# Moving taps, a lane tile, a norm and the order of the last outputs between engines in an eight-core vision tower

### Which function is being tuned?

```python
h = tok(x)                                  # gray, two 3x3 filters, abs, sum
h = h + attn0(layernorm(h))                 # 16 heads, random features, causal
h = h + ffn0(layernorm(h))                  # fp8-quantized linear layer
h = h + attn1(layernorm(h))                 # below
h = h + moe(layernorm(h))                   # 8 experts, top 2
...
def attn1(x):                               # 16 heads of 16
    q, k, v = x @ Wq.T, x @ Wk.T, x @ Wv.T
    beta = sigmoid(x @ Wb.T)
    q, k, v = (silu(short_conv(t, w)) for each)      # y += xp[:, k:k+L] * w[:, k], 4 taps
    q, k = l2norm(q), l2norm(k)
    # delta rule over the tokens t, state S per head
    v_new = (v_t - k_t @ S) * b_t;  S = S + outer(k_t, v_new);  o_t = q_t @ S
    o = o * rsqrt(mean(o * o) + EPS) * o_norm_w
    return o @ Wo.T
```

### What does the change do?

In `front`, for image 3 alone, ACT multiplies the convolution's last tap (index 3) straight from PSUM into `yc`, ahead of its copy into `raw`; DVE then does three taps for each third of the channels where it did four. `sums_out(1)` on DVE and `norm(1)` on ACT move from the start of `delta_rule` to the end of `front`. The identity matrix that the first substitution starts from was set in PSUM by two memsets on DVE; now ACT copies it from a tile that POOL sets anyway, after ACT's squares of image 2. Image 0's inverse is copied out by ACT after score group 16, where it was 14, and the pieces W, V and T of image 0 stand one score group, or one substitution slot on DVE, later. Two of the fillers `y1` become `y4`, beside the turnings of lanes (L2, L3); `v3` comes one scan step earlier. In `LAST`, image 0's projection (P0, a0, l0), the turnings K and R and the normings n and q stand in another order.

```diff
 def last_conv(r):
     dve.wait_ge(s_raw, at(p, r + 1, 3, **CREDIT))
     parts = (2 * r, 2 * r + 1)
-    for o in parts:
-        last = nc.vector.tensor_scalar(yc[:, o, :], raw[:, o, 3:T + 3], cwh[:, o, 3:4], None, ALU.mult)
-    last.then_inc(s_tap, 1)
     for k in range(3):
-        dve.wait_ge(s_tap, 3 * (p + r) + k + 1)
+        if k:
+            dve.wait_ge(s_tap, 3 * p + 2 * r + k)
...
     beta_out()
+    path.sums_out(dve, 1)
     for r in range(3):
         last_silu(r)
...
     if r == 0 and d:
         sc.wait_ge(s_yc, at(e, 1))
+    if b == NB:
+        for j in range(2):
+            A(yc[:, 2 * r + j, :], pf[:, r % 2, j * T:(j + 1) * T], ACT.Copy,
+              scale=cwh[:, 2 * r + j, 3:4])
     A(raw[:, 2 * r:2 * r + 2, 3:T + 3], pf[:, r % 2, :].rearrange("p (o t) -> p o t", o=2),
       ACT.Copy).then_inc(s_raw, 1)
...
+    path.norm(sc, 1)
     path.k_tokens(sc, 1)
...
-FIRST_PE = {23: [("W", 0)], 25: [("V", 0)], 27: [("T", 0)], 30: [("W", 1)],
+FIRST_PE = {24: [("W", 0)], 26: [("V", 0)], 28: [("T", 0)], 30: [("W", 1)],
             31: [("V", 1), ("z", 4), ("T", 1), ("z", 2)]}
-FIRST_ACT = {23: [("w", 0)], 25: [("v", 0)], 27: [("t", 0)], 30: [("w", 1)], 31: [("v", 1), ("t", 1)]}
-FIRST_DVE = {43: ("w", 0), 46: ("v", 0), 51: ("w", 1), 53: ("v", 1)}
+FIRST_ACT = {24: [("w", 0)], 26: [("v", 0)], 28: [("t", 0)], 30: [("w", 1)], 31: [("v", 1), ("t", 1)]}
+FIRST_DVE = {44: ("w", 0), 47: ("v", 0), 51: ("w", 1), 53: ("v", 1)}
...
-BESIDE = ("y1,y1,y1,L2 b2 y1,L3 b3 y1,y1,W20 W21,W22 W23,V20 V21 w2,V22 V23 W30,v2 W31 W32,T2 W33 V30,t2 w3 V31 V32 V33,v3 T3 O04 t3",
+BESIDE = ("y1,y1,y1,L2 b2 y4,L3 b3 y4,y1,W20 W21,W22 W23,V20 V21 w2,V22 V23 W30,v2 W31 W32,T2 W33 V30,t2 w3 V31 V32 V33 v3,T3 O04 t3",
...
-LAST = "m0 O24 O20 O21 O22 O23 e2 P0 a0 K2 O34 O30 O31 O32 O33 n2 q2 e3 l0 K3 R2 X0 r2 x0 n3 q3 R3 r3"
+LAST = "m0 O24 P0 O20 a0 O21 O22 O23 e2 O34 O30 K2 O31 O32 O33 n2 l0 e3 q2 R2 K3 X0 n3 r2 x0 q3 R3 r3"
...
     if n == 0:
-        eng.wait_ge(s_one, 2)
+        eng.wait_ge(s_one, 1)
...
-path.sums_out(dve, 1)
-nc.vector.memset(in_psum[0], 0.0).then_inc(s_one, 1)
-dve.wait_ge(s_one, 1)
-nc.vector.memset(in_psum[0][:, 0:CH * CH:CH + 1], 1.0).then_inc(s_one, 1)
 path.weights(dve, 1)
...
-path.norm(sc, 1)
 path.squares(sc, 2, sq)
+sc.wait_ge(s_eye, 2)
+A(in_psum[0], one[:, :, :].rearrange("p s t -> p (s t)"), ACT.Copy).then_inc(s_one, 1)
 path.one_head_scalar(sc, 2, k_head[2])
...
-if m == 14:
+if m == 16:
     y_out(0)
```

### What did one profiled run look like?

One profiled execution on the slowest core, in us unless ns is written; L12 is line 12 of the kernel. 1 busy time (PEld: TensorE's weight loads), 2 busy tenths in 40 slices (PEclk: granted clock), 3 DMA queues, 4 the chain that ended last, 5 costly groups with the idle time before them and its releaser, 6 DMA issues. The chain is left out here.

```text
span 591.9 us, 9461 instructions; the slowest of 8 cores (581.4 to 591.9 us)
## 1 busy us (share of the span) xinstructions
PE 522.0 (88%) x3862; PEld 409.0 (69%) x3862; DVE 350.5 (59%) x774; ACT 197.2 (33%) x310; POOL 170.7 (29%) x196
## 2 busy tenths in 40 slices
PE   9999977989998878787958888998995999999997
PEld 7776645656665646555746788677764888888885
DVE  6143587655598647938799989844455433334422
ACT  0024312612351252243655875061123222222221
POOL 0110100114422711231547889980000210201000
PEclk9998699989999988997968979969998899999999
DMA  5702000200000000000134634002600100000000
GB/s 147 182 0 56 2 0 1 56 1 19 1 2 1 19 0 2 19 0 1 55 47 96 112 73 108 1 2 83 204 1 2 35 1 18 19 18 2 19 0 18
DMA packets 43836, 21.02 MB, mean 36 GB/s; under 512 B 30591, under 2 KB 42385, under 8 KB 43793
## 3 DMA queue, kind: packets, MB, share of 16 engines
q1 hardware_dynamic: 43572, 20.36, 13.6%
q10 hardware_dynamic: 221, 0.06, 0.1%
HBM read 15.17 MB, written 5.24 MB: 34 GB/s over the span
## 5 line engine op out<-in xcount | busy, mean ns | idle before, releaser
L54 POOL TENSOR_TENSOR idle_pool<-idle_pool 1x1 f32<-1x1 f32 x14 | 4.8, 342 | 204.3 <-DVE ln_mv L784 202.6
L2281 PE MATMUL m_pH<-lanes_then_lead_in,head_then_expert_weights 128*128 128x256 f32 x256 | 62.9, 390 | 0.0
L2290 PE MATMUL m_pY<-head_then_expert_weights,m_hid 128*128 128x256 f32 x256 | 60.3, 379 | 0.0
L2185 DVE SCALAR_TENSOR_TENSOR m_acc<-m_pY,m_gate,m_acc 128x256 f32<-128x256 f32 x56 | 24.5, 479 | 59.7 <-PE m_pY L2290 59.7
L2226 ACT ACTIVATE m_hid<-m_pH,m_bi 128x256 f32<-128x256 f32 x64 | 26.8, 470 | 82.7 <-PE m_pH L2281 82.7
L2281 PEld LDWEIGHTS m_pH<-lanes_then_lead_in,head_then_expert_weights 128*128 128x128 f32 x256 | 48.8, 195 | 7.7 <-issue 1.3
L2290 PEld LDWEIGHTS m_pY<-head_then_expert_weights,m_hid 128*128 128x128 f32 x256 | 48.4, 190 | 6.5
L818 DVE TENSOR_TENSOR att<-p_ab,causal 128x768 f32<-128x768 f32 x32 | 30.4, 951 | 27.0 <-PE p_ab L1200 26.8
L1598 POOL TENSOR_TENSOR d_qk_causal<-d_qk_causal,causal 128x512 f32<-128x512 f32 x32 | 39.4, 1287 | 0.0
L1200 PE MATMUL p_ab<-feats 64*128 64x256 f32 (+1 forms) x256 | 30.3, 356 | 7.1 <-DVE att L818 7.1
L1200 PEld LDWEIGHTS p_ab<-feats 64*128 64x128 f32 x256 | 22.5, 190 | 18.2 <-DVE att L818 9.4
(11 more groups left out here) (292 smaller groups left out, 1086.2 us busy)
## 6 DMA issues: line engine op xcount, KB each, us to landing
head_then_expert_weights<-in_w_in SPq DMA_DIRECT2D x1, 2048.0 KB, 10.5
head_then_expert_weights<-in_w_dn SPq DMA_DIRECT2D x1, 2048.0 KB, 16.3
xin<-in_x SPq DMA_DIRECT2D x12, 132.0 KB
xin<-in_x SPq DMA_DIRECT2D x24, 65.0 KB
scr_lanes_k<-d_kk_of_chunks SPq DMA_DIRECT2D x3, 512.0 KB, 4.1
scr_h<-h SPq DMA_DIRECT2D x4, 256.0 KB, 2.2
lanes_then_lead_in<-scr_lanes_k SPq DMA_DIRECT2D x8, 128.0 KB, 3.5
d_squares<-scr_lanes_k SPq DMA_DIRECT2D x8, 128.0 KB, 3.5
```

The source lines that it names most:

```text
L2185: last = nc.vector.scalar_tensor_tensor(acc[:, t, :], pY[e % 2][:, t, :], gate[parity][:, t, e:e + 1], (acc if e else h3[parity])[:, t, :] ...
L2281: last = mm(pH[e % 2][:, f, :], wi[:, e, c, f * P:(f + 1) * P], xT[parity][:, c, :], start=(c == 0), stop=(c == CT - 1))
L2290: last = mm(pY[e % 2][:, t, :], hid[:, e % 2, c, t * P:(t + 1) * P], wd[:, e, c, :], start=(c == 0), stop=(c == CT - 1))
```

### What were the times without the change?

| what | value |
|---|---|
| median of 3 runs | 593.01 us (591.09 to 593.48) |
| the profiled execution's own time | 593.72 us |
| its span on the slowest core (all cores: 581.4 to 591.9) | 591.9 us |
| PE busy | 522.0 us, 88% |
| DVE busy | 350.5 us, 59% |
| ACT busy | 197.2 us, 33% |
| POOL busy | 170.7 us, 29% |
| 310 to 330 us of the span: DVE busy, PE's granted clock | 19.03 us, 0.89 |
| 330 to 350 us | 18.22 us, 0.83 |
| 350 to 370 us | 18.01 us, 1.00 |
| 370 to 390 us | 16.26 us, 0.90 |
| 390 to 410 us | 8.59 us, 0.84 |
| 410 to 430 us | 8.08 us, 1.00 |
| 450 to 465 us (15 us) | 4.79 us, 0.66 |

### What was expected?

DVE's substitutions were taken to set the pace until about 388 us, then PE and DVE in turn in the scan, then the outputs. 593.0 - 0.5 (moved work) - 0.4 (W) - 1.5 (clock), about 590.5 us; range 586.5 to 594.0.

### Faster or slower?

Change in run time: -0.5%.

The changed kernel took 589.89 us (588.57 to 591.66, 7 runs) where the kernel before took 593.01 (591.09 to 594.30, 7 runs): ratio 0.995, 95% interval 0.993 to 0.9971. In a later series, beside the kernel before again, it took 589.90 us where that took 593.66, ratio 0.9933 (0.9909 to 0.9957). Executions in which one die's clock was disturbed are left out throughout this document; of the run with the moved work put back only two were left.

The account below looks back on a forecast made before the run.

Parts of the forecast that it names:

- the term of the moved work: Front and first substitution: 3 us on paper comes off DVE, mostly replaced by waiting for image 0's lanes; 0.3 to 0.7 us gained.
- the last outputs: Tail of outputs: no gain, as P0 already hid image 2's merging and image 3's turning K3 now stands behind R2.
- The clock: Scan: four fillers beside the turnings keep PE busy; if the clock holds, two or three steps return 1.2 us each; 1.5 us taken.
- W of image 0 later: Substitutions: W of image 0 one slot later shortens DVE's wait for it, 0.4 us.
- VectorE's wait for ScalarE's norm: Work taken off DVE: most of a microsecond of waiting for ACT's norm, counted within the 3 us on paper.
- image 3's turning would start 1.5 us later: Tail of outputs: K3 starts 1.5 us later behind R2, part of the strongest case for the other side, 596.2 us.

### Why was the prediction right, and where it was off?

The time came out 0.6 us under the forecast of 590.5 us (its terms add up to 590.6) and inside the range. That it came so near is partly luck: the term of the moved work was too small, the last outputs cost what was put at nothing, the step of v3 that makes up for them was left out of the sum, and the slots and the moved work, summed apart, remove the same wait. The ratio of 0.995 lies on the line between faster by over 0.5% and within 0.5%, which were given 0.42 and 0.50.

**The main cause.** The gain of 3.1 us is mainly that of two parts, which added up where both were tried on one chip. The longer fillers beside the lane turnings keep TensorE at 2.4 GHz: with them alone, the scan from the turning of image 2's lanes to the second pair of images took 26.8 us on all eight cores, granted clock 1.00, where it took 26.7 to 30.4 with a clock of 1.00 on the short ones and 0.83 on the longest (in the whole change 26.3, as v3 takes off half a microsecond more). They gain nothing on a core that was at full clock. Put alone into the kernel before they saved 1.4 us (ratio 0.9973) on one chip, and with the fillers alone taken out of the changed kernel the gain was gone (593.3 us, ratio to the kernel before 1.0007). The work moved off VectorE saved 1.6 us put in alone (ratio 0.9978), and 1.5 more where it joined the fillers; without the fillers but with the new slots and orders beside it, it saved nothing in time (the 593.3 us above), and with the work put back the changed kernel took 590.0 and 590.3 us in two executions, so its share is the less sure one. The mean of all cores' spans is steadier than the slowest: the fillers alone took 1.1 and 1.2 us off it on two chips, and the moved work 1.0 alone and 1.3 beside the fillers. Clock and busy time of cores 3 and 1 of the kernel before, in that scan (columns: stretch, length, busy time of PE, PEld, DVE, ACT, POOL, granted clock, DMA share and GB/s):

```profile
382.00:392.00 10.00, 8.46 (x54) 6.06 (x58) 6.99 (x9) 6.44 (x7) 10.00 (x9) 0.70 0.01 2
392.00:412.00 20.00, 18.43 (x313) 16.15 (x306) 8.82 (x13) 4.75 (x6) 5.14 (x7) 0.89 0.09 25
```

```profile
382.00:392.00 10.00, 7.34 (x50) 4.94 (x52) 8.29 (x13) 4.48 (x5) 10.00 (x9) 1.00 0.00 0
392.00:412.00 20.00, 18.43 (x338) 16.17 (x330) 9.36 (x14) 6.71 (x8) 8.19 (x9) 1.00 0.21 56
```

and of core 3 of the changed kernel:

```profile
382.00:392.00 10.00, 9.85 (x108) 8.05 (x110) 7.31 (x9) 6.68 (x7) 10.00 (x9) 1.00 0.01 2
392.00:412.00 20.00, 18.70 (x322) 15.62 (x312) 9.78 (x15) 4.51 (x6) 5.16 (x7) 1.00 0.25 78
```

Before, the same idle gaps of PE lowered the clock on core 3 and left it at 1.00 on core 1. After, PE is busy 9.85 of 10 us and the clock stays. The Trainium skill, "TensorE: Matmul & The Clock Gate", section "HAM oscillation — how this bites in real kernels", describes a kernel whose waits for DMAs send the engine back to half speed each time; the trace agrees on core 3, with 1.81 us for eight matmuls behind a gap of 1.25 us, and not on core 1, where they took 1.06 us behind the same gap.

**The clock, forecast as 1.5 us, with half a hope.** The forecast was that the fillers hold the clock and that two or three steps of the scan give back 1.2 us each, cut to 1.5 in all as the clock might not hold. The mechanism and the place were right: the update that made VectorE wait 2.46 us takes 1.25. The size was read off one core. That core stood for the slow ones (the change took 4.1 us off its two stretches, 0.5 of it by v3), not for the median (0.9 us, half of it by v3). The metric takes the slowest of eight, so what counts is how often some core falls into the slow case. Counting every core of every run on one chip, 36% of the spans of the kernel before were above 589 us, 21% with the fillers alone, 6% with the moved work too and none with the whole change. In time the fillers gave 1.4 us alone on one chip, nothing on another, and 2.4 where the changed kernel without them (593.3 us) ran beside two variants that kept them (590.9 both); in the mean of all cores these are 1.2, 1.1 and 1.3 to 1.4 us. Why the times differ more is open; with the slowest of eight cores some of it can be chance.

**The moved work, forecast as 0.3 to 0.7 us.** The forecast was that the freed work turns into a wait for image 0's lanes. The wait came: VectorE stands 2.03 us before its first substitution, and it begins 5.6 to 5.7 us after the block in either kernel; the front gained 0.54 us. One part of the freed time was counted that no row shows, VectorE's wait for ScalarE's norm: in the kernel before, VectorE set the lane tile until 305.64 us, and the norm was done at 305.58. The step that failed is the conclusion that all the rest of the freed work is lost at the lanes. With the work moved alone, the stretch from the first substitution to the first state was 0.9 us shorter and the kernel 1.6 us faster. What became shorter is a later wait of VectorE in that stretch, for ScalarE's half of W (next paragraph). For image 1 the way there can be followed: GpSimd, whose lanes hang on VectorE's products of image 1 and not on the first substitution, began its own substitution 1.6 us sooner in that run (12.4 us after the block's begin for 14.0). VectorE waits over 0.25 us for image 1's W on 13 of 32 cores in the profiles without the moved work, and on one of 56 with it.

**W of image 0 later, forecast as 0.4 us.** The forecast was that VectorE's wait for it gets shorter. The wait is there, and larger than the forecast took it: in the kernel before, VectorE's waits for ScalarE's half of W (image 0 or 1) add up to 0.2 to 1.6 us a core, 1.2 in the median; in the changed kernel to nothing on five cores, to 0.2 and 0.3 us on two and to 2.3 on one. VectorE on core 3 of the kernel before, then on cores 3 and 6 of the changed kernel:

```profile
355.91 0.75 DVE L1640 SCALAR_TENSOR_TENSOR qkv_of_images<-p_pair,parity,qkv_of_images 128x512 f32<-128x512 f32 x1 [1.27 <-ACT qkv_of_images L1771]
```

```profile
356.86 0.75 DVE L1644 SCALAR_TENSOR_TENSOR qkv_of_images<-p_pair,parity,qkv_of_images 128x512 f32<-128x512 f32 x1 [0.20 <-ACT qkv_of_images L1771]
```

```profile
354.89 0.75 DVE L1644 SCALAR_TENSOR_TENSOR qkv_of_images<-p_pair,parity,qkv_of_images 128x512 f32<-128x512 f32 x1 [2.28 <-ACT qkv_of_images L1771]
```

The slots are not alone in this. With the moved work put back and the new slots kept, the stretch took 65.62 us, 0.9 less than before; with the old slots and the moved work it took 65.72 and 65.67; with both 65.31. Each alone removes most of the same wait, so their gains of 0.9 us do not add.

What was missed is PE's clock in that stretch. Core 3 of the kernel before:

```profile
338.00:342.00 4.00, 1.68 (x14) 1.35 (x12) 3.38 (x14) 2.86 (x5) 3.53 (x7) 0.97 0.24 4
342.00:346.00 4.00, 3.62 (x17) 3.62 (x18) 3.69 (x9) 2.63 (x5) 3.54 (x6) 0.50 0.35 135
346.00:350.00 4.00, 4.00 (x26) 4.00 (x26) 3.76 (x8) 3.23 (x6) 3.53 (x7) 0.68 0.94 130
```

and core 0 of the changed kernel:

```profile
338.00:342.00 4.00, 3.45 (x27) 3.13 (x27) 3.35 (x15) 3.85 (x7) 3.53 (x7) 1.00 0.23 4
342.00:346.00 4.00, 3.15 (x26) 2.83 (x26) 3.69 (x10) 3.99 (x7) 3.53 (x7) 1.00 0.34 133
```

PE idled for over half of 338 to 342 us and then ran at 0.50; on that core of the changed kernel it has work there and keeps its clock. In the kernel before, every core has such a spell at half speed from about 38 us after the block's begin, about 7 us long on cores 0, 3 and 4 and half as long on the others; these three are the ones that wait 1.1 to 1.3 us for image 0's W. No core has it there in the five profiles with the new slots. The kernel with the moved work put back is one of them, so the slots are enough for that.

The sum has no term for the core on which W comes late after all. On core 6 of the changed kernel VectorE waited 2.28 us and the stretch took 68.26 us. PE of that core:

```profile
298.00:308.00 10.00, 5.75 (x26) 5.27 (x26) 7.18 (x22) 9.08 (x14) 7.63 (x8) 0.50 0.58 107
308.00:321.00 13.00, 12.29 (x78) 9.25 (x82) 12.37 (x33) 5.56 (x11) 11.45 (x20) 0.50 0.37 82
```

It stood at half speed for 24 us around the block's begin, where the other seven cores did for 14. A core with these 24 us, and with a wait of 2 to 3 us for image 0's W, is found 13 times among the 56 of the seven profiles with the moved work and not among the 32 of the four without it. So the moved work shortens the stretch on most cores and goes with a longer one on some; why those miss the rise of the clock is open.

**The last outputs, forecast to gain nothing.** They lose. They were put back together with v3 in one run. With the old order the tail took 19.18 us on six cores, where the new order takes 19.64 at its best. The reason given, that image 3's turning would start 1.5 us later, is what the trace shows (1.5 us behind the merging of its halves), though most of it is hidden, as the squaring after it used to stand behind two copies on ACT. The cost does not show in the medians (19.65 us in both kernels), as five cores of the kernel before took 19.65 us or more too; its three shortest took 19.19. In the total, v3 one step earlier saved about as much (0.46 us); that edit was left out of the sum altogether.

### What carries over to other kernels?

Where all cores run the same program and the slowest sets the time, read a stretch on every core before pricing it: a spread between cores with a granted clock under 1 on the long ones is worth more than its median says, and a filler that costs TensorE 1.3 us of useless matmuls can pay for itself. Work taken off a busy engine comes to a stop at the next transfer that was not asked for sooner, yet part of it can still arrive, since other engines do not wait for that transfer. Two edits that remove the same wait do not add, so look for the wait and not for the edit. Two edits that cancel leave no mark in the total: undo an order of outputs by itself before keeping it.

### What did the hardware show that was not expected?

With the fillers alone, on a chip where the kernel before was also slower (594.31 us), TensorE's granted clock was 0.81 in every 1 us stretch from 468 to 482 us on one core, with PE busy throughout; before and after it was 1.00. So not every value between a half and 1 is a mean of the two levels. Experts that had this took up to 137.4 us, those without it 134.1 and 134.6. With the moved work alone, on the same chip, six cores had it too. The Trainium skill, "TensorE: Matmul & The Clock Gate", section "Seeing it yourself", tells of a peak-current limit that takes a die to 13/16 of the clock when three of its cores run dense matmuls; 0.81 agrees with that level, but in both runs cores 6 and 7 had it for 15.2 us and cores 4 and 5 of the same die never, and no run here shows which cores were dense at that moment. And the same gap of 1.25 us in PE's work halved the clock on one core of the kernel before and left another at 1.00, in the same execution.
